# Batch 1's projections one round later, stacks cleared by transfers, two weighted sums on VectorE

## Chip, cores and metric

The kernel runs on one core of one Trainium2 chip. The metric is the device time of one execution in microseconds (us).

## What is computed

`x` has 8 batches of 512 tokens of 128 numbers, all float32. The reference is a "macaron": half an expert feed-forward, an attention, half an expert feed-forward, each on the normalized rows and added to `x`.

```python
x = x + 0.5 * ffn(layernorm(x))
x = x + attn(layernorm(x))
x = x + 0.5 * ffn(layernorm(x))
# ffn: logits = x @ Wg (8 experts); top 2, softmax of their logits as gates
#      sum of gate * (relu(x @ W1[e] + b1[e]) @ W2[e] + b2[e]) over the two (inner size 512)
#      + relu(x @ Ws1 + bs1) @ Ws2 + bs2                 (shared expert)
# attn: 16 heads of 8; softmax(q @ k.T / sqrt(8)) @ v, then @ Wo + bo
```

## The kernel before

All synchronization is written by hand: each engine runs its own list of instructions in order and waits on semaphores. Large products are made from a high and a low part of float32, three products each.

**First feed-forward.** Routing runs batch by batch beside the shared expert (`sh[0]`). Rows are scattered by GpSimd's indirect DMAs to `sorted_rows`, one region for each expert, after SP has filled the padding (`pads_in`). Then `ex[0]` works through 23 blocks of 512 rows (`*_blocks`). SP's queue loads a block's two weights and its rows, 0.79 MB, into one of two buffers (`load`, lines 826 to 837), once the block two before has been split up. TensorE turns the rows (L303), makes the four hidden groups and the four output groups, and the next block's rows are turned after the second group (`turn_x`). VectorE casts the first weight to its high part (L670), forms low parts (L691, L702, L707) and copies results out (L716, L718). GpSimd makes the low part of the second weight (L787), then issues the four indirect DMAs that send the rows of the block three before to `expert_rows` (L796). The result copy waits for the sends of two blocks before it.

**Clears.** Attention's k stack `k_st` lies in the same memory as `xT`, which the shared expert reads until `sh[0]["h_ps"]` reaches 32. It has 4 groups of 1 MiB, and `v_st` is 2 MiB. GpSimd clears them (L811, L814, L817) in its list of block work: group 0 in block 0, group 1 and `v_st` in block 1, the last two groups in blocks 21 and 22, behind the block's subtraction and sends.

**Attention** runs in rounds, `FIRST_ROUND` = -2 on. A round has 64 steps; in step s of round t TensorE makes the transposed scores of batch t (L944) and, 32 steps ahead, the plain scores whose maxima VectorE reduces (L935, L1096), ScalarE takes the exponentials (L1034), and every fourth step sums with v (L956). One PSUM bank serves everything small; `MISC` says which step does what for which batch: a turn of batch t+2's rows (`xT`, step 31), its projections q (35) and k (46), v of batch t+1 (29), transposed maxima (`nmaxT`, 6, 22, 39, 54), and others. Each of these waits until the one before it in `misc_before` has been read. q and k go through ScalarE (bias, L1059; high part, L1071) and VectorE (low part, L1148), then by SP to DRAM (`parts`, L1253, six stores) and back as stacks (`stack`, L1229 to L1235, six loads a group). So round -2 prepares batch 0, round -1 prepares batch 1 and holds the first 32 plain scores of batch 0, and round 0 is the first with transposed scores.

**Weighted sums.** The two expert rows of each token come back by `sp_pick` (L864). GpSimd multiplies them by the gates and adds them to `X` (L1197, L1200, L1202) for every batch of attention; VectorE then takes statistics (L454), GpSimd the reciprocal root (L471, L473), VectorE normalizes (L479). The last stage uses `dve_combine` on VectorE for the same sum (L760), eight operations a batch, of which the last four wait for the first.

Of the kernel before, what the change touches and what calls it, by code (L numbers as in the profile page):

```python
# [18 lines left out]
F32 = mybir.dt.float32  # L19
# [8 lines left out]
P = 128  # L28
# [26 lines left out]
def macaron(nc, x_in, Wq, bq, Wk, bk, Wv, bv, Wo, bo, Wg, W1, b1, W2, b2, Ws1, bs1, Ws2, bs2, out):  # L55
# [39 lines left out]
    with ctx:  # L95
# [115 lines left out]
        qk_out = sem("qk_out"); stack_const = sem("stack_const")  # L211
# [572 lines left out]
        def pool_blocks(pool, s, count):  # L784
            def w2(k, par):
                pool.wait_ge(s["w2_hi"], k + 1)
                pool.tensor_tensor(w2_lo[:, par, :, :].rearrange("p c d -> p (c d)"), w2_raw[:, par, :],  # L787
                                   w2_hi[:, par, :, :].rearrange("p c d -> p (c d)").bitcast(F32), ALU.subtract)\
                    .then_inc(s["w2_lo"], 1)

            def send(k, par, half):

                pool.wait_ge(s["rows"], 2 * (k + 1))
                alone(pool)
                for j in range(SUB):
                    pool.indirect_dma_start(ys, bass.IndirectOffsetOnAxis(ap=result_i[:, par, j:j + 1], axis=0),  # L796
                                            y_rows[:, par, j, 0:D], None).then_inc(s["stored"][par], 16)

            def body(k, par, half):
                if exists(k, count):  # L800
                    w2(k, par)
                if exists(k - 3, count):
                    send(k - 3, 1 - par, half - 2 + par)
                if s is ex[0] and isinstance(k, int) and k < count:

                    if k == 0:
                        pool.wait_ge(sh[0]["h_ps"], FC * NSH)
# [12 lines left out]


        def sp_blocks(sp, s, f, count):
# [16 lines left out]
            def body(k, par, half):  # L839
                load(k, par, half)  # L840

# [43 lines left out]

        def number(what, b, g):

            return G * b + g + 1 if what in ("nmaxT", "turn") else b + 1
# [5 lines left out]
        def misc_before(t, step):  # L894

            keys = sorted(MISC)
            i, u = keys.index(step), t
            while True:
                i -= 1
                if i < 0:  # L900
                    i, u = len(keys) - 1, (u - 1 if isinstance(u, int) else t - 1)
                    if isinstance(u, int) and u < FIRST_ROUND:
                        return None
                what, db, g = MISC[keys[i]]
                if present(u, what, db, g):
                    return what, number(what, u + db, g)
# [21 lines left out]
        def pe_attention(pe):  # L928
# [31 lines left out]
            def misc(t, par, step):  # L960
                what, db, g = MISC[step]
# [45 lines left out]
            def round_(t, par, half):  # L1007
                for s in range(STEPS):
# [10 lines left out]
                    if s in MISC and present(t, *MISC[s]):  # L1019
# [10 lines left out]
        def act_attention(act):  # L1030
# [10 lines left out]
            def misc(t, par, half, step):  # L1041
                what, db, g = MISC[step]
# [19 lines left out]
            def qk_parts(t, step):  # L1062
                what, db, g = MISC[step]
# [9 lines left out]
            def round_(t, par, half):  # L1073
                for s in range(STEPS):
# [7 lines left out]
                    if s in MISC and MISC[s][0] in ("ctxT", "v", "xT", "q", "k", "rT") and present(t, *MISC[s]):  # L1082
                        misc(t, par, half, s)
                    if s - 1 in MISC and present(t, *MISC[s - 1]):
# [6 lines left out]
        def dve_attention(dve):  # L1091
# [18 lines left out]
            def misc(t, par, half, step):  # L1110
                what, db, g = MISC[step]
# [39 lines left out]
            def round_(t, par, half):  # L1151
                for s in range(STEPS):
                    if exists(t + 2, BATCH):
                        if 4 * QT < s <= 5 * QT:
                            if s == 4 * QT + 1:
# [28 lines left out]
                    if s in MISC and MISC[s][0] not in ("ctxT", "v", "xT") and present(t, *MISC[s]):  # L1184
# [4 lines left out]
        def pool_attention(pool):  # L1189
            pool.sem_inc(kept, 1)  # L1190
            for t in range(FIRST_ROUND, ROUNDS):
                if t + 2 < BATCH:
                    b, rows = t + 2, picked[:, t % 2, :, :, :]
                    x = X[:, QT * b:QT * (b + 1), :]
                    gates = gate[:, :, QT * b:QT * (b + 1)].rearrange("p e q -> p q e")
# [3 lines left out]
                    pool.wait_ge(at["weighed"], 2 * b + 1)  # L1199
                    pool.tensor_tensor(x, x, rows[:, :, 0, :], ALU.add).then_inc(at["weighed"], 1)  # L1200
                    pool.wait_ge(at["weighed"], 2 * b + 2)
                    pool.tensor_tensor(x, x, rows[:, :, 1, :], ALU.add).then_inc(rt[0]["combined"], 2 * QT)  # L1202

# [11 lines left out]
        def sp_attention(sp):  # L1215
# [39 lines left out]
            def round_(t, par, half):  # L1255
                if exists(t + 2, BATCH) and (not isinstance(t, int) or t >= 0):
                    sp_pick(sp, 0, t + 2, par)
                for g in range(G):

                    b, of = (t, g + 3) if g == 0 else (t + 1, g - 1)  # L1260
                    if exists(b, BATCH):
                        stack(b, par if g == 0 else 1 - par, of)
                        if isinstance(t, int) and t == -1 and g == 1:
# [4 lines left out]
                if exists(t + 2, BATCH):  # L1268
# [5 lines left out]
            sp.wait_ge(at["init"], G + 2)  # L1274
# [46 lines left out]
        def _(pool):  # L1321
# [16 lines left out]
                               base=0, pattern=[[1, P]], channel_multiplier=-1).then_inc(pool_const, 1)  # L1338
            pool_route(pool)
# [30 lines left out]
        def _(act):  # L1370
# [4 lines left out]
            act.wait_ge(at["init"], G + 2)  # L1375
# [46 lines left out]
```

## Time and profile before

| | |
|---|---|
| median of 3 runs | 1094.21 us (1092.6 to 1096.94) |
| the profiled execution's own time | 1093.86 us |
| its span | 1092.1 us, granted TensorE clock 0.938 |
| TensorE (PE) busy | 945.1 us, 87% |
| VectorE (DVE) busy | 850.4 us, 78% |
| ScalarE (ACT) busy | 697.0 us, 64% |
| GpSimd (POOL) busy | 475.8 us, 44% |
| DMA | 105.35 MB, mean 96 GB/s |

Times in the trace count from the start of the span. The first expert stage runs from 116.64 (first load) to 304.38 (last send issued), attention from there to some 750 and the second feed-forward after it. In rows of the trace, L12 is line 12 of the kernel; "SPq" is a DMA issued from SP's queue; what stands in brackets is the idle time ahead of an instruction and what ended it.

### The profile page before, as it was taken

The page shows a single profiled execution, that of the slowest core. Times are in us where ns is not written, and L with a number is a line of the kernel's source. Part 1 is how long each engine was busy: PE and PEld are TensorE (multiplying, and loading weights), DVE is VectorE, ACT ScalarE, POOL GpSimd, SP SyncE. Part 2 cuts the span into 40 slices and gives each one's busy share as a digit, 9 for nine tenths or more (in the row PEclk, how much of TensorE's full clock was granted, in tenths as well). Part 3 has the DMA queues.
Part 4 walks back from the last instruction along what each step waited for, and adds up shares of the span by engine and source line. Part 5 has one row for each costly group of instructions (what it writes and reads, how often), then busy time and mean ns, then how long its engine had stood idle before and what let it go on. Part 6 is the DMA issues. An engine that isn't in the chain of part 4 may idle for free. (4 is left out here: it accounts for less than half of the span.)

```text
span 1092.1 us, 19272 instructions
## 1 busy us (share of the span) xinstructions
PE 945.1 (87%) x4864; PEld 619.9 (57%) x4864; DVE 850.4 (78%) x2133; ACT 697.0 (64%) x1232; POOL 475.8 (44%) x467
## 2 busy tenths in 40 slices
PE   2798589999515999999999899999996789999995
PEld 2576367777303555555555445555543567777774
DVE  5777589999415978888888789898963579999768
ACT  0456468888401476767675566766673478888784
POOL 2777358888850201111222204130304528888830
PEclk9999799999855899999999899999997789999999
DMA  6113335555113313131413114031100434545335
GB/s 183 48 48 130 108 111 157 157 159 157 39 55 106 113 36 112 31 101 36 133 35 95 57 35 131 29 103 36 56 3 23 152 108 155 154 154 154 100 95 163
DMA packets 86885, 105.35 MB, mean 96 GB/s; under 512 B 14552, under 2 KB 52568, under 8 KB 86808
## 3 DMA queue, kind: packets, MB, share of 16 engines
q1 hardware_dynamic: 76824, 83.90, 25.7%
q0 software_dynamic: 9984, 20.60, 5.7%
q8 instruction: 27, 0.44, 0.2%
q14 instruction: 50, 0.41, 0.1%
HBM read 62.41 MB, written 41.45 MB: 95 GB/s over the span
## 5 line engine op out<-in xcount | busy, mean ns | idle before, releaser
L1096 DVE TENSOR_REDUCE sb_nmax<-banks 128x1 f32<-128x512 f32 x512 | 331.2, 680 | 42.6 <-PE banks L935 35.8
L1034 ACT ACTIVATE sb_probs<-banks 128x512 f32<-128x512 f32 x320 | 179.0, 604 | 108.5 <-PE banks L944 103.5
L944 PE MATMUL banks<-sb_xb,sb_xT 128*128 128x512 f32 x512 | 228.6, 451 | 3.2 <-ACT sb_probs L1034 2.8
L935 PE MATMUL banks<-sb_xT,sb_xb 128*128 128x512 f32 x512 | 213.4, 423 | 16.1 <-DVE sb_nmax L1096 12.2
L796 POOL DMA_INDIRECT expert_rows<-sb_y_rows,sb_result_i x184 | 196.5, 1068 | 50.3 <-issue 49.7
L707 DVE TENSOR_TENSOR sb_h_lo<-banks,sb_h_hi 128x512 fp32r<-128x512 f32 x248 | 165.4, 686 | 45.3 <-ACT sb_h_hi L410 43.6
L944 PEld LDWEIGHTS banks<-sb_xb,sb_xT 128*128 128x128 f32 x512 | 96.5, 190 | 129.1 <-ACT sb_probs L1034 77.3
L410 ACT ACTIVATE sb_h_hi<-banks 128x512 fp32r<-128x512 f32 x248 | 148.7, 599 | 14.4 <-PE banks L297 2.5
L404 ACT ACTIVATE banks<-banks,sb_b_col 128x512 f32<-128x512 f32 x184 | 122.5, 666 | 30.4 <-PE banks L297 19.8
L935 PEld LDWEIGHTS banks<-sb_xT,sb_xb 128*128 128x128 f32 x512 | 99.8, 195 | 53.0 <-DVE sb_nmax L1096 36.3
L773 POOL DMA_INDIRECT sorted_rows<-sb_y_rows,sb_row_i x64 | 62.4, 975 | 94.1 <-DVE sb_row_i L542 76.8
L956 PE MATMUL banks<-sb_probs,sb_v_st 128*32 128x512 f32 x640 | 101.9, 604 | 0.1
L1034 ACT ACTIVATE sb_w_raw<-banks 128x512 f32<-128x512 f32 x128 | 73.0, 597 | 39.8 <-PE banks L944 35.9
L295 PE MATMUL banks<-sb_xb,sb_w_hi 128*128 128x512 f32 x184 | 85.7, 466 | 11.4 <-DVE sb_w_lo L691 5.8
L471 POOL TENSOR_SCALAR sb_vare<-sb_mv 128x4 f32<-128x4 f32 x24 | 5.6, 232 | 186.2 <-DVE sb_mv L464 186.1
L787 POOL TENSOR_TENSOR sb_w_lo<-sb_w_raw,sb_w_hi 128x512 fp32r<-128x512 f32 x46 | 59.8, 1299 | 56.5 <-DVE sb_w_hi L697 55.6
L773 POOL DMA_INDIRECT sorted_rows<-sb_xn,sb_row_i x64 | 62.9, 983 | 27.4 <-issue 17.9
L296 PE MATMUL banks<-sb_xb,sb_w_hi 128*128 128x512 f32 x184 | 74.1, 402 | 0.0
L297 PE MATMUL banks<-sb_xb,sb_w_lo 128*128 128x512 f32 x184 | 74.0, 402 | 0.0
L295 PE MATMUL banks<-sb_h_hi,sb_w_hi 128*128 128x512 f32 x184 | 73.0, 397 | 0.2 <-POOL sb_w_lo L787 0.2
L297 PE MATMUL banks<-sb_h_hi,sb_w_lo 128*128 128x512 f32 x184 | 72.7, 395 | 0.0
L296 PE MATMUL banks<-sb_h_lo,sb_w_hi 128*128 128x512 f32 x184 | 72.0, 391 | 0.0
(178 smaller groups left out, 1740.0 us busy)
## 6 DMA issues: line engine op xcount, KB each, us to landing
sb_w_raw<-in_L_ffn_W_dram SPq DMA_DIRECT2D x92, 256.0 KB
sb_x_rows<-sorted_rows SPq DMA_DIRECT2D x46, 260.0 KB
sb_picked<-expert_rows SPq DMA_DIRECT2D x16, 512.0 KB, 4.9
sb_xb<-q_stacks SPq DMA_DIRECT2D x32, 192.0 KB
sb_xT<-k_stacks SPq DMA_DIRECT2D x128, 48.0 KB
sorted_rows<-sb_no_tokens SPq DMA_DIRECT2D x16, 260.0 KB, 2.7
q_stacks<-sb_qk_hi SPq DMA_DIRECT2D x14, 256.0 KB
k_stacks<-sb_qk_hi SPq DMA_DIRECT2D x14, 256.0 KB
```

Source lines behind the costliest of these rows:

```text
L295: pe.matmul(o, wh, xh, start=first, stop=False)
L296: pe.matmul(o, wh, xl, start=False, stop=False)
L297: return pe.matmul(o, wl, xh, start=False, stop=last)
L404: act.activation(bank[:, H_BANK + c, :], bank[:, H_BANK + c, :], ACT.Relu, bias=bias)\
L410: act.activation(h_hi[:, c, :], bank[:, H_BANK + c, :], ACT.Copy).then_inc(s["h_hi"], 1)
L707: dve.tensor_tensor(h_lo[:, c, :], bank[:, H_BANK + c, :], h_hi[:, c, :].bitcast(F32), ALU.subtract)\
L773: pool.indirect_dma_start(xs, bass.IndirectOffsetOnAxis(ap=row_i[:, QT * b + t, j:j + 1], axis=0), rows[:, t, :], None).then_inc(s["scatte ...
L796: pool.indirect_dma_start(ys, bass.IndirectOffsetOnAxis(ap=result_i[:, par, j:j + 1], axis=0), y_rows[:, par, j, 0:D], None).then_inc(s["s ...
L935: pe.matmul(bank[:, S_BANK + third(par, j), :], q_st[:, g, qt * P:(qt + 1) * P], k_st[:, g, r, :], start=True, stop=True).then_inc(at["s_p ...
L944: pe.matmul(bank[:, ST_BANK + third(par, s), :], k_st[:, g, r, kt * P:(kt + 1) * P], q_st[:, g, :], start=True, stop=True).then_inc(at["st ...
L1034: act.activation(ring(s), bank[:, ST_BANK + third(par, s), :], ACT.Exp).then_inc(at["probs"], 1)
L1096: dve.tensor_reduce(nmax[:, g % 2, r:r + 1, qt], bank[:, S_BANK + third(par, j):S_BANK + third(par, j) + 1, :], AX.X, ALU.max, negate=True ...
```

## The change

1. `MISC` is replaced by `table(t)`: in round -1 a table without xT, q and k (`FIRST`, and the transposed maxima of batch 0's group 0 at step 50 in place of 54), in round 0 one that has batch 1's xT, q and k at steps 3, 9 and 13 beside batch 2's at 31, 35 and 46 (`SECOND`). SP's six stores for batch 1 move from the end of round -1 to round 0, ahead of batch 1's first stack.
2. The four groups of `k_st` are cleared by four DMAs from a zero row of `probs`, issued by SP right after the load of block 1. `v_st` is cleared by GpSimd at the head of its program.
3. The weighted sums of batches 0 and 1 are made by `dve_combine` on VectorE, in odd steps 1 to 15 of rounds -2 and -1. GpSimd does those of batches 2 to 7.

```diff
-        qk_out = sem("qk_out"); stack_const = sem("stack_const")
+        qk_out = sem("qk_out"); stack_const = sem("stack_const"); stack_zero = sem("stack_zero")
...
-                if s is ex[0] and isinstance(k, int) and k < count:
-
-                    if k == 0:
-                        pool.wait_ge(sh[0]["h_ps"], FC * NSH)
-                    if 2 <= k < count - 2:
-                        return
-                    g = k if k < 2 else k - count + 4
-                    pool.memset(k_st[:, g, :, :].bitcast(F32), 0.0).then_inc(at["init"], 1)
-
-                    if g == 1:
-                        pool.memset(v_st[:, :, :, :, :], 0.0).then_inc(at["init"], 1)
-                    if g == 3:
-                        pool.wait_ge(at["init"], 4)
-                        pool.memset(v_st[:, :, :, :, HD], 1.0).then_inc(at["init"], 1)
...
             def body(k, par, half):
                 load(k, par, half)
+                if s is ex[0] and isinstance(k, int) and k == 1:
+
+                    sp.wait_ge(sh[0]["h_ps"], FC * NSH)
+                    for g in range(G):
+                        sp.dma_start(k_st[:, g, :, :].bitcast(F32),
+                                     probs[:, 0, :].unsqueeze(1).to_broadcast([P, R, SEQ])).then_inc(stack_zero, 16)
...
+        LATE = ("xT", "q", "k")
+        FIRST = {k: v for k, v in MISC.items() if v[0] not in LATE and v != ("nmaxT", 1, 0)} | {50: ("nmaxT", 1, 0)}
+        SECOND = MISC | {3: ("xT", 1, 0), 9: ("q", 1, 0), 13: ("k", 1, 0)}
+
+        def table(t):
+            if isinstance(t, int) and t in (-1, 0):
+                return SECOND if t == 0 else FIRST
+            return MISC
...
-                        mm = pe.transpose(o[:, j * P:(j + 1) * P], xa[:, par, j, 0:D], ident[:, :])
+                        mm = pe.transpose(o[:, j * P:(j + 1) * P], xa[:, par if db % 2 == 0 else 1 - par, j, 0:D], ident[:, :])
...
                     if exists(t + 2, BATCH):
+                        early = isinstance(t, int) and t < 0
+                        if early and s % 2 and s < 4 * QT:
+                            dve_combine(dve, rt[0], t + 2, par, half + 1, s // 2)
                         if 4 * QT < s <= 5 * QT:
-                            if s == 4 * QT + 1:
+                            if s == 4 * QT + 1 and not early:
                                 dve.wait_ge(rt[0]["combined"], 2 * QT * (t + 3))
...
+                if 0 <= t and t + 2 < BATCH:
                     gates = gate[:, :, QT * b:QT * (b + 1)].rearrange("p e q -> p q e")
...
+                first, second = (isinstance(t, int) and t == u for u in (-1, 0))
                 for g in range(G):
 
+                    if second and g == 1:
+                        parts(1, 1)
...
-                if exists(t + 2, BATCH):
+                if exists(t + 2, BATCH) and not first:
 
                     parts(t + 2, par, 0, 1 if isinstance(t, int) and t == -2 else G)
...
-            sp.wait_ge(at["init"], G + 2)
+            sp.wait_ge(stack_zero, 16 * G)
...
+            pool.memset(v_st[:, :, :, :, :], 0.0).then_inc(at["init"], 1)
+            pool.wait_ge(at["init"], 1)
+            pool.memset(v_st[:, :, :, :, HD], 1.0).then_inc(at["init"], 1)
             pool_route(pool)
```

Everywhere else `MISC` becomes `table(t)`, and GpSimd's waits on `weighed` count from round 0.

## Rows read from the trace of the kernel before

**Rows 1.** The page: busy us, share of the span and instructions of each engine

```profile
PE 945.1 (87%) x4864; PEld 619.9 (57%) x4864; DVE 850.4 (78%) x2133; ACT 697.0 (64%) x1232; POOL 475.8 (44%) x467
```

**Rows 2.** The page, groups by line: busy us, mean ns | idle before

```profile
L796 POOL DMA_INDIRECT expert_rows<-sb_y_rows,sb_result_i x184 | 196.5, 1068 | 50.3 <-issue 49.7 <-DVE sb_y_rows L718 0.3
...
L670 DVE CAST sb_w_hi<-sb_w_raw 128x512 fp32r<-128x512 f32 x46 | 51.9, 1127 | 8.0 <-DMA sb_w_raw<-in_L_ffn_W_dram 7.9
```

**Rows 3.** Order of time, GpSimd, end of the first expert stage (start us, us)

```profile
280.29 1.83 POOL L811 MEMSET sb_xT<- 128x2048 f32 x1
...
288.31 1.82 POOL L811 MEMSET sb_xT<- 128x2048 f32 x1
...
290.47 0.96 POOL L796 DMA_INDIRECT expert_rows<-sb_y_rows,sb_result_i  x1
...
304.38 0.95 POOL L796 DMA_INDIRECT expert_rows<-sb_y_rows,sb_result_i  x1 [0.30 <-issue]
```

**Rows 4.** Order of time, start of the first expert stage, VectorE, GpSimd, TensorE

```profile
133.38 6.29 DVE L670 CAST sb_w_hi<-sb_w_raw 128x512 fp32r<-128x512 f32 x1
...
135.81 3.51 POOL L814 MEMSET sb_v_st<- 128x4096 f32 x1
...
141.29 0.50 PE L295 MATMUL banks<-sb_xb,sb_w_hi 128*128 128x512 f32 x1 [4.79 <-DVE sb_w_lo L691]
...
145.75 0.60 PE L303 MATMUL banks<-sb_ident,sb_x_rows 128*128 128x128 f32 x4
```

**Rows 5.** Order of time, head of attention

```profile
310.57 1.91 POOL L1197 TENSOR_TENSOR sb_picked<-sb_picked,sb_gate 128x1024 f32<-128x1024 f32 x1 [5.24 <-DMA sb_picked<-expert_rows]
...
315.36 0.87 DVE L454 BATCH_NORM_STATS2 sb_bn<-sb_X 128x6 f32<-128x128 f32 x4 [17.95 <-POOL sb_X L1202]
```

**Rows 6.** Order of time, VectorE, the round ahead (round -1)

```profile
344.17 0.69 DVE L1148 TENSOR_TENSOR sb_qk_lo<-banks,sb_qk_hi 128x512 fp32r<-128x512 f32 x1 [3.05 <-ACT sb_qk_hi L1071]
344.77 6.66 DVE L1096 TENSOR_REDUCE sb_nmax<-banks 128x1 f32<-128x512 f32 x11
353.55 0.69 DVE L1148 TENSOR_TENSOR sb_qk_lo<-banks,sb_qk_hi 128x512 fp32r<-128x512 f32 x1 [2.12 <-ACT sb_qk_hi L1071]
```

**Rows 7.** Order of time, TensorE, round 0: steps 13, 17, 31, 33 and 53

```profile
373.66 0.50 PE L944 MATMUL banks<-sb_xb,sb_xT 128*128 128x512 f32 x1
...
376.71 0.50 PE L944 MATMUL banks<-sb_xb,sb_xT 128*128 128x512 f32 x1
...
388.80 0.60 PE L1001 MATMUL banks<-sb_ident,sb_x_rows 128*128 128x128 f32 x4
...
390.79 0.50 PE L944 MATMUL banks<-sb_xb,sb_xT 128*128 128x512 f32 x1
...
410.08 0.50 PE L944 MATMUL banks<-sb_xb,sb_xT 128*128 128x512 f32 x1
```

**Rows 8.** Order of time, SP's queue: block 1's last and block 2's first load

```profile
120.53 0.45 SPq L836 DMA_DIRECT2D sb_w_raw<-in_L_ffn_W_dram  x1
126.22 0.33 SPq L832 DMA_DIRECT2D sb_w_raw<-in_L_ffn_W_dram  x1
```

**Rows 9.** Windows: busy us by engine, granted clock, DMA share, GB/s

```profile
19.00:21.00 2.00, 1.12 (x6) 0.71 (x4) 1.34 (x7) 0.00 (x0) 0.00 (x0) 1.00 1.05 403
124.00:126.00 2.00, 1.87 (x5) 1.52 (x6) 0.45 (x2) 0.10 (x1) 1.46 (x2) 0.50 0.04 11
128.00:130.00 2.00, 1.42 (x6) 0.76 (x5) 1.90 (x3) 1.97 (x4) 0.00 (x0) 0.98 0.98 306
142.00:146.00 4.00, 4.00 (x14) 3.13 (x13) 2.72 (x6) 1.92 (x3) 1.28 (x1) 0.61 0.00 0
```

**Rows 10.** DMA issues: KB each, median us to landing

```profile
sorted_rows<-sb_no_tokens SPq DMA_DIRECT2D x1, 1820.0 KB, 8.3
```

**Rows 11.** Order of time, GpSimd, first stage

```profile
24.73 1.23 POOL L773 DMA_INDIRECT sorted_rows<-sb_xn,sb_row_i  x1 [8.75 <-DMA sorted_rows<-sb_no_tokens]
```

**Rows 12.** Order of time, VectorE, last stage: the eight sums of a batch

```profile
1066.70 2.18 DVE L760 SCALAR_TENSOR_TENSOR sb_X<-sb_picked,sb_gate,sb_X 128x128 f32<-128x128 f32 x8
```

More of the change, by code:

```diff
@@ L894, in misc_before @@
         def misc_before(t, step):
-            keys = sorted(MISC)
+            keys = sorted(table(t))
             i, u = keys.index(step), t
@@ L900, in misc_before @@
                 if i < 0:
-                    i, u = len(keys) - 1, (u - 1 if isinstance(u, int) else t - 1)
+                    u = u - 1 if isinstance(u, int) else t - 1
                     if isinstance(u, int) and u < FIRST_ROUND:
                         return None
-                what, db, g = MISC[keys[i]]
+                    keys = sorted(table(u))
+                    i = len(keys) - 1
+                what, db, g = table(u)[keys[i]]
                 if present(u, what, db, g):
@@ L960, in misc @@
             def misc(t, par, step):
-                what, db, g = MISC[step]
+                what, db, g = table(t)[step]
                 b = t + db
@@ L1018, in round_ @@
                             context(b, of_par, q - 2)
-                    if s in MISC and present(t, *MISC[s]):
+                    if s in table(t) and present(t, *table(t)[s]):
                         misc(t, par, s)
@@ L1041, in misc @@
             def misc(t, par, half, step):
-                what, db, g = MISC[step]
+                what, db, g = table(t)[step]
                 b = t + db
@@ L1062, in qk_parts @@
             def qk_parts(t, step):
-                what, db, g = MISC[step]
+                what, db, g = table(t)[step]
                 b = t + db
@@ L1080, in round_ @@
                         prob(t, par, s)
-                    if s in MISC and MISC[s][0] in ("ctxT", "v", "xT", "q", "k", "rT") and present(t, *MISC[s]):
+                    if s in table(t) and table(t)[s][0] in ("ctxT", "v", "xT", "q", "k", "rT") and present(t, *table(t)[s]):
                         misc(t, par, half, s)
-                    if s - 1 in MISC and present(t, *MISC[s - 1]):
+                    if s - 1 in table(t) and present(t, *table(t)[s - 1]):
                         qk_parts(t, s - 1)
@@ L1110, in misc @@
             def misc(t, par, half, step):
-                what, db, g = MISC[step]
+                what, db, g = table(t)[step]
                 b = t + db
@@ L1183, in round_ @@
                             max_parts(ahead, of // (QT * R))
-                    if s in MISC and MISC[s][0] not in ("ctxT", "v", "xT") and present(t, *MISC[s]):
+                    if s in table(t) and table(t)[s][0] not in ("ctxT", "v", "xT") and present(t, *table(t)[s]):
                         misc(t, par, half, s)
@@ L1198, in pool_attention @@
                         .then_inc(at["weighed"], 1)
-                    pool.wait_ge(at["weighed"], 2 * b + 1)
+                    pool.wait_ge(at["weighed"], 2 * t + 1)
                     pool.tensor_tensor(x, x, rows[:, :, 0, :], ALU.add).then_inc(at["weighed"], 1)
-                    pool.wait_ge(at["weighed"], 2 * b + 2)
+                    pool.wait_ge(at["weighed"], 2 * t + 2)
                     pool.tensor_tensor(x, x, rows[:, :, 1, :], ALU.add).then_inc(rt[0]["combined"], 2 * QT)
+                if t + 2 < BATCH:
                     pool_rstd(pool, at, t + 2, t % 2)
@@ L1262, in round_ @@
                         stack(b, par if g == 0 else 1 - par, of)
-                        if isinstance(t, int) and t == -1 and g == 1:
+                        if first and g == 1:
                             parts(0, 0, 1, G)
@@ L1374, in _ @@
             act.wait_ge(dve_const, DVE_CONSTS)
-            act.wait_ge(at["init"], G + 2)
+            act.wait_ge(at["init"], 2)
             act_attention(act)
```

## The prediction

> **What bounds the kernel now.** I began with the page: TensorE is busy 87% of the span [rows 1], but a share says nothing of a place, so I read the places that the edits touch. First GpSimd in the first expert stage (groups by line, then its order of time). A send is a DMA issue of 1.07 us, a block has four of them and a subtraction, and they follow each other without a pause: the stage ends when GpSimd has issued its last send at 304.38 [rows 2, 3]. Two clears of 1.8 us stand in that queue near its end [rows 3]. Then the start of the stage, where something odd stands: a cast on VectorE (about 1.1 us elsewhere) takes 6.29 us and ends just after GpSimd's clears end, and TensorE idles 4.79 us for the subtraction behind it [rows 4]. Then the head of attention: from the landing of the picked rows to the first statistics (310.57 to 315.36) only GpSimd works [rows 5]. In the round ahead VectorE's reductions set the pace and stop twice for batch 1's q and k [rows 6]. From round 0 on TensorE is the pace; it has no gaps [rows 7].
>
> **The change, part by part, on the profiled execution (span 1092.1, own time 1093.86).**
>
> *Clears leave GpSimd's tail.* One takes 1.8 us from 280.29 on; the other, with the small one behind it, stands between 288.31 and the next send at 290.47, 2.16 us [rows 3]. Without them twelve sends come forward by 1.8 + 2.1 = 3.9 us. A block's result copy needs only that the sends of two blocks before it have landed, so the queue stays full. Nothing covers the clears, as no other engine issues sends. Gain 3.9; lower bound 2.1, if block 22's subtraction has to wait for VectorE's cast in place of the first clear.
>
> *Clears leave the stage's start.* The cast that was held (133.38 to 139.67) would end near 134.5: 5.2 us of VectorE, and of that TensorE's 4.79 us of idle time [rows 4].
>
> *But four transfers of 1 MiB come in, on the queue that loads the blocks.* They are issued as soon as block 1's load is out (120.53 + 0.45), since what they wait for, the shared blocks, is done by then. Block 2's load is issued at 126.22 as before [rows 8], but behind 4.19 MB on the same queue. What was ahead of them has drained at 124: 11 GB/s from there [rows 9]. The trace has no large transfer from SBUF to SBUF. Nearest are 403 GB/s (2 KB rows from SBUF to DRAM with the queue full) and 306 GB/s (a block's load from DRAM) [rows 9]; and the whole 1820 KB fill landed 8.3 us after its issue, 224 GB/s with its latency in it [rows 10]. I take 400, as the source is on chip in the first: 10.5 us. Then block 2's 0.79 MB at 306 GB/s is 2.6 us, and I allow 0.8 us for its end to be seen: block 2 has landed at L = 137.9. At 306 GB/s L is 141.1, at 224 it is 146.1.
>
> What is queued behind it: VectorE stops at the cast for block 2, TensorE at the turn of block 2's rows, so the second half of block 1 is done after L and not, as before, beside the held cast. From L: the turn 1.1; four groups of three products, 4.3, at the low clock, which this stretch had too after its idle time (0.61 granted [rows 9]); then 2.8 for the four groups to the next turn. That turn stands at L + 8.2, against 145.75 before [rows 4]. So this place moves by L - 137.5: +0.4 at 400 GB/s, +3.6 at 306, +8.6 at 224. The 5 us of the held cast are paid again as a wait for data. GpSimd's full queue starts one block later and passes all of it on. If the transfers cost nothing it would be -5.
>
> The page "DMA: Bandwidth & Descriptors" of the Trainium skill (Queues, rings and completion order) says that each DMA engine consumes its descriptors in ring order, a rule that speaks against this change. The same page (Where 436 GB/s comes from) gives 435 GB/s as the ceiling between SBUF and SBUF; an estimate by that page is 9.6 us for the four, 0.9 us less than the figure that I use.
>
> *The clear of the value stack goes to the head.* It is 3.8 us on GpSimd, ahead of its first work on batch 0, and going by the held cast it may hold VectorE's small casts there as well. But GpSimd itself stands idle for 8.75 us before its first scatter, at 24.73, for the padding fill to land [rows 11], and what it does from there is what the stage waits for. Late by at most 3.8 with 8.75 of cover: cost 0; 3.8 if the cover were gone.
>
> *First two weighted sums on VectorE.* Eight dependent operations take 2.18 us in the last stage [rows 12], against 4.79 from the landing to the first statistics [rows 5]: gain 2.6 for batch 0, all of it on the path. Batch 1's eight stand behind batch 0's low part of k and end before batch 0's first stack is there: 0; 2.2 if they did not.
>
> *Batch 1's turn, q and k move from the round ahead to round 0.* In the round ahead eleven reductions take 6.66 us back to back [rows 6]. VectorE stood still 3.05 us and then worked 0.69 us for q, and 2.12 + 0.69 us for k [rows 6]: 6.55, about 6.4 without the overlap with neighbours. All of that leaves. I take 0.3 off, since with the pause gone the reductions may catch up with the second stack's landing. Gain 6.1. SP's six stores leave this round as well; nothing waited for them.
>
> In round 0 the three come to steps 3, 9 and 13, where TensorE has no gaps. Four plain steps take 376.71 - 373.66 = 3.05; the twenty from 390.79 to 410.08, which hold q, k, one turn and one transposition of maxima, take 19.29 against 15.25, 4.04 more. The turn of the rows is 0.6 [rows 7]. The other turn is of the same form, so q and k cost 2.8 to 4.0. With 0.4 to 0.6 for the turn of the rows the bounds are 3.2 and 4.6; since the three stand closer here (four steps apart and not eleven), so that one waits for the other's low part, 3.8, and 5.0 as the upper end. SP's six stores now stand between the maxima of step 6 and batch 1's first stack: k is ready some 3 us after step 13, stores 4, landing 2, stack 2.3 and its landing 2, so 13 us after step 13; scores want it at step 32, which is 15 us and the added 4 later. Behind them in the queue are the maxima of step 22, which need not wait. Cost 0, with some 6 us of slack. Net: -6.1 + 3.8 = -2.3.
>
> **Sum.** -3.9 + 0.4 + 0 - 2.6 - 2.3 = -8.4. The profiled execution goes to 1085.5 by its own time and 1083.7 by its span. It lies 0.35 under the median of the runs, so the predicted median is 1094.2 - 8.4 = 1085.8.
>
> **Rivals.**
>
> *A. Forecast.* The transfers run at 350 GB/s or more and only take the place of the held cast: 1083 to 1088. Chance 0.56.
>
> *B. The four transfers are slower than that,* 222 to 310 GB/s. For it: each row is read and written in the same memory, which no row shows. Against: 306 and 403 are both reached with one end there. The start then gives +3.6 to +8.6 and not +0.4: 1089 to 1094. Chance 0.20.
>
> *C. The move gives nothing.* Round 0 stalls as long as the round ahead did: the low parts wait for ScalarE, which has exponentials in between, while reductions that TensorE needs are queued behind them on VectorE. For it: the three are bunched in ten steps. Against: twenty steps with both cost 4.04. Then -2.3 becomes 0 to +2: 1088 to 1090. Chance 0.13.
>
> *D. Slower than before: block 2 starves.* Its price is 4.19 MB over the rate, less 10.5 us. Below 222 GB/s it is more than the 8.4 us that the whole gives. At half the load's rate, 153 GB/s, the four take 27.4 us: +17, 1103. Against it: only that the rows above are faster. Chance 0.06.
>
> *E. The transfers cost nothing,* because block 2's load passes them. Then the held cast's 5 us come on top: 1080. Against it: the load is issued when they are under way, on the same queue. Chance 0.05.
>
> 0.5% is 5.5 us, about what a measurement of this kernel can tell from no change, so the bounds are 1088.7 and 1099.7. Faster: A, E and a fourth of B and C, 0.69. Same: the rest of B and C, 0.25. Slower: D, 0.06. The range may leave out 0.2: 1082 to 1092 takes in A, C and B down to 250 GB/s.
>
> **What would show it.** In the profile after: the cast for block 2 in its usual 1.1 us, but with some 4 us of idle time ahead of it that block 2's load ends (over 8: B or D; none: E). No clear among GpSimd's last sends. Eight weighted sums in 2.2 us before the first statistics. From the first scores to the first transposed scores some 20 us and not 26, and 3 to 5 us more for the first twenty steps of round 0. The prediction is wrong if round 0 loses over 5 us, or if the wait for block 2 passes 12.

## The result, and the profile after

The changed kernel takes 1086.22 us (median of four runs, 1085.54 to 1087.52); the kernel before, measured beside it, 1093.77 (1092.6 to 1096.94). The ratio is 0.9928, 95% interval [0.9903, 0.9952]: 7.9 us faster, interval 5.2 to 10.6. The forecast was 1085.8, 8.4 us faster. The span of the profiled execution went from 1092.1 to 1085.0. The page, busy time by engine, beside [rows 1]:

```profile
PE 943.5 (87%) x4864; PEld 618.3 (57%) x4864; DVE 851.7 (78%) x2149; ACT 696.3 (64%) x1232; POOL 460.0 (42%) x457
```

This page could not have told where 7 us went; four marks in the order of time can. They are the issues on SP's queue of block 0's load and of the first picked rows, and TensorE's first transposed score of round 0 and that of its step 22 (start us):

| from, to | before | after | difference | forecast |
|---|---|---|---|---|
| start to block 0's load | 116.64 | 117.81 | +1.17 | 0 |
| to the picked rows: first expert stage | 306.62 | 304.72 | -3.07 | -3.5 |
| to the first transposed score: head of attention, round ahead | 363.63 | 353.27 | -8.46 | -8.7 |
| to that of step 22: where round 0 takes in batch 1's work | 380.32 | 374.08 | +4.12 | +3.8 |
| to the end of the span | 1092.1 | 1085.0 | -0.86 | 0 |

TensorE's rows around the round ahead, first those of the kernel before, then those of the changed kernel:

```profile
337.80 2.37 PE L935 MATMUL banks<-sb_xT,sb_xb 128*128 128x512 f32 x4 [2.94 <-DMA sb_xT<-k_stacks]
...
363.63 0.63 PE L944 MATMUL banks<-sb_xb,sb_xT 128*128 128x512 f32 x1
```

```profile
333.66 9.55 PE L938 MATMUL banks<-sb_xT,sb_xb 128*128 128x512 f32 x16 [6.11 <-DMA sb_xT<-k_stacks]
...
353.27 0.40 PE L947 MATMUL banks<-sb_xb,sb_xT 128*128 128x512 f32 x1
```

From the first plain score to the first transposed one it is 19.61 us against 25.83.

Nothing in the edits explains the first and the last line of the table. The first scatter waits for the padding fill as before [rows 11], which landed 1.1 us later in this execution:

```profile
25.81 1.23 POOL L773 DMA_INDIRECT sorted_rows<-sb_xn,sb_row_i  x1 [9.55 <-DMA sorted_rows<-sb_no_tokens]
```

**Start of the first expert stage**, in order of time; the rows beside [rows 4] and [rows 8]:

```profile
117.81 0.37 SPq L817 DMA_DIRECT2D sb_w_raw<-in_L_ffn_W_dram  x1
...
122.19 4.62 SPq L830 DMA_DIRECT2D sb_xT<-sb_probs  x4
...
129.99 0.35 SPq L817 DMA_DIRECT2D sb_w_raw<-in_L_ffn_W_dram  x1
...
130.53 1.14 SPq L819 DMA_DIRECT2D sb_x_rows<-sorted_rows  x1
...
131.77 1.29 SPq L821 DMA_DIRECT2D sb_w_raw<-in_L_ffn_W_dram  x1
...
139.67 0.63 DVE L670 CAST sb_w_hi<-sb_w_raw 128x512 fp32r<-128x512 f32 x1 [4.19 <-DMA sb_w_raw<-in_L_ffn_W_dram]
139.69 1.12 PE L303 MATMUL banks<-sb_ident,sb_x_rows 128*128 128x128 f32 x4 [5.41 <-DMA sb_w_raw<-in_L_ffn_W_dram]
...
147.46 0.60 PE L303 MATMUL banks<-sb_ident,sb_x_rows 128*128 128x128 f32 x4
```

The cast for block 2 is short again, and 4.19 us of idle time stand ahead of it, ended by block 2's load. The next turn is at 147.46; counted from block 0's load that is 29.65 us, and 29.11 before. One stall took the place of the other, at this turn. The same stretch by windows: columns from:to, length, busy us (instructions) of PE, PEld, DVE, ACT and POOL, granted clock, DMA share, GB/s:

```profile
126.00:130.00 4.00, 4.00 (x13) 3.17 (x13) 1.68 (x3) 2.99 (x5) 0.81 (x1) 0.52 1.05 391
130.00:134.00 4.00, 3.51 (x16) 2.47 (x14) 3.71 (x9) 2.96 (x6) 0.17 (x1) 1.00 1.04 385
134.00:138.00 4.00, 0.28 (x2) 0.00 (x0) 0.69 (x1) 1.28 (x3) 1.09 (x1) 0.83 1.05 339
138.00:142.00 4.00, 2.31 (x8) 2.02 (x9) 1.16 (x2) 1.09 (x2) 0.00 (x0) 0.50 0.56 176
142.00:146.00 4.00, 4.00 (x16) 3.23 (x15) 2.93 (x6) 2.84 (x5) 0.00 (x0) 0.81 0.00 0
```

The transfers move 385 to 391 GB/s and fill the DMA engines (share 1.04 and 1.05). TensorE is idle for 5.41 us, and in the window in which it starts again the granted clock is 0.50, its 1.2 GHz level.

**GpSimd's tail**, beside [rows 3]: no clear is in it any more, and its last send is

```profile
302.47 0.95 POOL L796 DMA_INDIRECT expert_rows<-sb_y_rows,sb_result_i  x1 [0.30 <-issue]
```

**Head of attention and round ahead**, VectorE, beside [rows 5] and [rows 6]:

```profile
308.71 2.19 DVE L760 SCALAR_TENSOR_TENSOR sb_X<-sb_picked,sb_gate,sb_X 128x128 f32<-128x128 f32 x8 [13.18 <-DMA sb_picked<-expert_rows]
311.05 0.87 DVE L454 BATCH_NORM_STATS2 sb_bn<-sb_X 128x6 f32<-128x128 f32 x4 [0.15 <-DVE sb_X L760]
...
325.34 2.18 DVE L760 SCALAR_TENSOR_TENSOR sb_X<-sb_picked,sb_gate,sb_X 128x128 f32<-128x128 f32 x8
...
334.50 9.66 DVE L1099 TENSOR_REDUCE sb_nmax<-banks 128x1 f32<-128x512 f32 x16 [2.83 <-PE banks L938]
...
344.83 1.89 DVE L1099 TENSOR_REDUCE sb_nmax<-banks 128x1 f32<-128x512 f32 x3 [0.26 <-PE banks L938]
...
346.84 7.84 DVE L1099 TENSOR_REDUCE sb_nmax<-banks 128x1 f32<-128x512 f32 x13
...
363.89 0.69 DVE L1151 TENSOR_TENSOR sb_qk_lo<-banks,sb_qk_hi 128x512 fp32r<-128x512 f32 x1 [1.86 <-ACT sb_qk_hi L1074]
...
368.32 0.69 DVE L1151 TENSOR_TENSOR sb_qk_lo<-banks,sb_qk_hi 128x512 fp32r<-128x512 f32 x1 [1.35 <-ACT sb_qk_hi L1074]
```

From the landing to the first statistics it is 2.34 us (4.79 before). The thirty-two reductions of the round ahead run from 334.50 to 354.68 with one pause of 0.26: 20.2 us against 26.4. The two low parts of batch 1 stand in round 0 now, each after a wait for ScalarE.

### The profile page after: what moved, and what is told of

Its sections match the earlier page's. It is cut to its first block and busy times, and to the rows that moved or that the text cites. A ratio compares the mean times of both kernels' runs of the same rounds, so it can differ in the third digit from the quotient of the medians.

```text
span 1085.0 us, 19281 instructions
## 1 busy us (share of the span) xinstructions
PE 943.5 (87%) x4864; PEld 618.3 (57%) x4864; DVE 851.7 (78%) x2149; ACT 696.3 (64%) x1232; POOL 460.0 (42%) x457
## 5 line engine op out<-in xcount | busy, mean ns | idle before, releaser
L404 ACT ACTIVATE banks<-banks,sb_b_col 128x512 f32<-128x512 f32 x184 | 122.7, 667 | 26.4 <-PE banks L297 14.0
```

Of the source, the lines that this page charges most:

```text
L404: act.activation(bank[:, H_BANK + c, :], bank[:, H_BANK + c, :], ACT.Relu, bias=bias)\
```

## The experiments

All were timed beside the kernel before: the changed kernel in one session, the four rows below it in a second, the last four in a third. So two rows are compared by their ratios, and a difference of two of them is uncertain by some 2.5 to 4.5 us. "Stage" below is the time from the issue of block 0's load to that of the first picked rows. "Late" and "behind block 1" say where the clearing transfers stand.

| kernel | ratio, 95% interval | us against before | stage |
|---|---|---|---|
| before | | | 189.98 |
| changed | 0.9928 [0.9903, 0.9952] | -7.9 | 186.91 |
| move only | 0.9979 [0.9964, 0.9994] | -2.3 | 191.27 |
| sums only | 0.9984 [0.9967, 1.0] | -1.8 | 190.90 |
| clears only | 0.9978 [0.9964, 0.9993] | -2.4 | 188.98 |
| changed, transfers late | 0.9889 [0.9871, 0.9907] | -12.1 | 181.02 |
| changed, six MiB | 0.9983 [0.9963, 1.0003] | -1.9 | 193.35 |
| before, values cleared at the head | 0.9952 [0.9932, 0.9972] | -5.3 | 185.61 |
| changed, two and two | 0.9876 [0.9842, 0.9909] | -13.6 | 179.68 |
| late, even steps | 0.9897 [0.9864, 0.993] | -11.3 | 180.89 |

The stage is the same code in before, move only and sums only (189.98 to 191.27), and in changed and clears only (186.91, 188.98): it differs by up to 2 us between executions of the same work. A part of that is the clock after the stall: from 142 to 146 us it was 0.81 in changed and 0.59 in clears only, whose next turn came 1.26 us later.

The stage can be parted at the turn behind the stall. From there to the last send it is 158.63, 158.90, 158.76 and 159.06 us in the four kernels that have the clears in GpSimd's tail (before, move only, sums only, values cleared at the head), and 155.01, 155.82, 155.05 and 155.11 in four that don't and have no more than two transfers there (changed, clears only, six MiB, two and two). This measures the tail by itself: 3.6 us.

### The three parts alone

**Move only:** the kernel before with only this,

```
+        LATE = ("xT", "q", "k")
+        FIRST = {k: v for k, v in MISC.items() if v[0] not in LATE and v != ("nmaxT", 1, 0)} | {50: ("nmaxT", 1, 0)}
+        SECOND = MISC | {3: ("xT", 1, 0), 9: ("q", 1, 0), 13: ("k", 1, 0)}
...
+                    if second and g == 1:
+                        parts(1, 1)
...
-                if exists(t + 2, BATCH):
+                if exists(t + 2, BATCH) and not first:
```

> The kernel before with the move of batch 1's turn, q and k alone (clears and weighted sums as before). My theory: the round ahead loses VectorE's two pauses (about 6 us), round 0 gains 3.2 to 5.0 us, net -1.9 to -2.3 us against the kernel before, 1091.5 to 1092. Rival C (the move gives nothing): 0 to +2 us, 1094 to 1096.

Measured: -2.3 us (interval -3.9 to -0.7), the forecast of the move (-2.3). From the picked rows to the first transposed score it took 51.15 us against 57.01 before (-5.9); from there to step 22 20.99 against 16.69 (+4.3). These two give -1.6.

**Sums only:**

```
+                        early = isinstance(t, int) and t < 0
+                        if early and s % 2 and s < 4 * QT:
+                            dve_combine(dve, rt[0], t + 2, par, half + 1, s // 2)
...
+                if 0 <= t and t + 2 < BATCH:
                     (GpSimd's product and two sums)
```

> The kernel before with the first two weighted sums on VectorE alone. My theory: -2.4 to -2.6 us against the kernel before (4.79 us from landing to first statistics become 2.2), batch 1's sums cost nothing. Rival: batch 1's eight operations delay the first scores, and the gain is under 0.5 us.

Measured: -1.8 us (-3.6 to 0). Picked rows to first transposed score 54.91 against 57.01: -2.1. At batch 0's statistics 2.45 us are won, so batch 1's sums cost next to nothing.

**Clears only:**

```
-                    pool.memset(k_st[:, g, :, :].bitcast(F32), 0.0)      (four, one per turn)
-                    pool.memset(v_st[:, :, :, :, :], 0.0)                (behind block 1)
+                    for g in range(G):                                   (SP, behind block 1's load)
+                        sp.dma_start(k_st[:, g, :, :].bitcast(F32),
+                                     probs[:, 0, :].unsqueeze(1).to_broadcast([P, R, SEQ]))
+            pool.memset(v_st[:, :, :, :, :], 0.0)                        (program's head)
```

> The kernel before with the change of the clears alone: k stack by four transfers after block 1's load, value stack at the head. My theory: -3.6 us at the tail of the first expert stage and about +0.5 at its start, so -2.5 to -3.5 us against the kernel before. In the trace the first scatter comes at 24.7 if the head costs nothing; should it come near 25.8, as in the changed kernel, the clear at the head (or what it does to the padding fill) costs 1.1 us, and the total is near -2.

Measured: -2.4 us (-3.9 to -0.8), forecast -3.5. The test for the head does not tell: the first scatter is at 25.52 here, but at 25.50 and 25.56 in move only and sums only, which have no clear at the head, and at 24.73 in late, even steps, which has one. Its trace has the changed kernel's picture at the start of the stage:

```profile
139.32 0.63 DVE L670 CAST sb_w_hi<-sb_w_raw 128x512 fp32r<-128x512 f32 x1 [4.65 <-DMA sb_w_raw<-in_L_ffn_W_dram]
...
148.13 0.60 PE L303 MATMUL banks<-sb_ident,sb_x_rows 128*128 128x128 f32 x4
```

The three parts add up to -6.5 and the whole measured -7.9. The intervals allow that they simply add; they touch different places.

### Where the clearing transfers stand

**Transfers late:** the changed kernel, one condition.

```
-                if s is ex[0] and isinstance(k, int) and k == 1:
+                if s is ex[0] and isinstance(k, int) and k == count - 1:
```

> The changed kernel with the four transfers issued after block 22's load in place of block 1's. If the wait at block 2 comes from these transfers standing ahead of block 2's load in the same queue, it goes (no idle time ahead of the cast for block 2), and the time falls by 5 to 6 us to about 1081, 13 us under the kernel before. If block 2's wait has another cause, or the stage's end is set by something else, it stays within 1 us of the changed kernel (1086). If the transfers disturb the sends at the stage's end, the last send comes later by up to 10 us after its forecast and the gain goes.

Measured: -12.1 us against before. In its order of time:

```profile
133.97 1.03 DVE L670 CAST sb_w_hi<-sb_w_raw 128x512 fp32r<-128x512 f32 x1
...
139.50 0.60 PE L303 MATMUL banks<-sb_ident,sb_x_rows 128*128 128x128 f32 x4
```

Neither stall is there: no idle time, no held cast, and the turn of the next block is 22.36 us after block 0's load, against 29.11 before and 29.65 in the changed kernel. So at this turn the two stalls cost 6.8 and 7.3 us. The stage is 5.9 us shorter than the changed kernel's (181.02, 186.91), and the kernel 4.2 by the two ratios (0.9 to 7.5).

The stage wins less than the turn because the four transfers cost something at the other end too. They fill the DMA engines while GpSimd's sends are under way (266 to 278), and VectorE's copy of a result, which waits for earlier sends to land, stands still for them; the next subtraction on GpSimd then waits for VectorE (windows with the columns of those above, then two rows):

```profile
266.00:270.00 4.00, 3.70 (x21) 2.82 (x20) 4.00 (x8) 3.30 (x7) 3.51 (x4) 1.00 1.04 399
270.00:274.00 4.00, 4.00 (x19) 3.29 (x18) 2.74 (x5) 2.32 (x4) 3.09 (x4) 1.00 1.04 380
274.00:278.00 4.00, 4.00 (x21) 3.18 (x20) 2.68 (x6) 3.88 (x7) 2.34 (x3) 1.00 1.02 363
```

```profile
274.33 0.17 DVE L716 CAST sb_result_i<-sb_result 128x4 uint32<-128x4 f32 x1 [1.59 <-DMA expert_rows<-sb_y_rows,sb_result_i]
...
275.51 1.28 POOL L787 TENSOR_TENSOR sb_w_lo<-sb_w_raw,sb_w_hi 128x512 fp32r<-128x512 f32 x1 [1.44 <-DVE sb_w_hi L697]
```

From the turn to the last send it takes 156.41 us (156.26 in late, even steps, where the copy waits 0.80), against 155.0 to 155.8 with no transfers or two there: about 1 us.

**Six MiB:** the changed kernel with the value stack cleared by two more transfers behind the four.

```
+                    for kp in range(2):
+                        sp.dma_start(v_st[:, kp, :, :, :] (as 2048 columns),
+                                     probs[:, 0, :].unsqueeze(1).to_broadcast([P, R, SEQ]))
...
-            pool.memset(v_st[:, :, :, :, :], 0.0)      (program's head; the ones are set by GpSimd before attention)
```

> The changed kernel with six MiB instead of four written ahead of block 2's load: v_st's two MiB come by two more transfers of the same form behind the four, and its clear at the program's head goes (the ones are set by GpSimd as it enters the attention). Theory (block 2's load stands behind the clearing transfers in the queue and these move at about 400 GB/s): two MiB more are 5.2 us, block 2's weights land and the whole kernel ends 4.5 to 5.5 us later than in the changed kernel, about 1091.5 us. Rival (a load's packets share the DMA engines with the clearing transfers as equals, or the one step of slack in the blocks' pipeline takes most of it): 0 to 2.5 us later. If the transfers' own rate is 300 GB/s and not 400: 7 us later.

Measured: -1.9 us against before, so 6.0 us behind the changed kernel by the two ratios (expected 4.5 to 5.5; the intervals leave 2.5 to 9.5). Block 2's cast in its order of time:

```profile
144.69 0.62 DVE L670 CAST sb_w_hi<-sb_w_raw 128x512 fp32r<-128x512 f32 x1 [9.94 <-DMA sb_w_raw<-in_L_ffn_W_dram]
```

Its windows, with the columns of those above:

```profile
130.00:134.00 4.00, 3.08 (x13) 2.17 (x12) 3.02 (x8) 3.14 (x7) 0.86 (x1) 1.00 1.05 387
134.00:138.00 4.00, 0.00 (x0) 0.00 (x0) 0.69 (x1) 0.59 (x2) 0.40 (x1) 0.74 1.04 386
138.00:142.00 4.00, 0.00 (x0) 0.00 (x0) 0.00 (x0) 0.00 (x0) 0.00 (x0) 0.50 1.03 348
```

The wait for block 2 is 9.94 us and not 4.19, 5.75 more, for 2.10 MB more, which at 387 GB/s take 5.4 us. Two transfers more ahead of it, their time later.

Where does it wait? Mostly on SP: the first issue of block 2's load ends 17.2 us after block 0's load in this kernel (134.11) and 12.5 in the changed one (130.34), so 4.6 of the 5.9 us by which the cast is later (27.74 and 21.86) have passed before the load is in the queue. But once issued it still waits. From the end of that issue to the cast it is 9.33 us in the changed kernel and 10.58 here, where block 0's takes 4.26 and 4.42. From block 0's load to 130.34 the DMA engines of the changed kernel moved 3.90 MB (201 GB/s to 122, 367 from there), and those of this one 5.50 MB to 134.11 (202 and 370). Less the loads of two blocks that leaves an estimated 1.9 and 2.4 MB of the clearing transfers still to move. At 387 GB/s these take 4.8 and 6.1 us, and added to block 0's time 9.1 and 10.5, within 0.3 of both. So the load waited for all that was left ahead of it; that a load which shares the engines would have been there sooner is argued and not run.

**Two and two:** two transfers behind block 1's load, two behind block 22's.

```
+                if s is ex[0] and isinstance(k, int) and k in (1, count - 1):
...
+                    for g in ((0, 1) if k == 1 else (2, 3)):
```

> The changed kernel with two of its four clearing transfers behind block 1's load and two behind block 22's. Theory (the delay of block 2 is the queue ahead of its load, 1 MiB each at 400 GB/s = 2.6 us): two MiB less ahead of it give 5.2 us of the weights' landing back, more than the 4.2 us that VectorE waited, so block 2's cast waits for its load under 1 us and the kernel ends within 1 us of the one with all four late (1082 to 1083 us in the same runs). Rival (the gain of the late version came from the four being out of the stage between the shared feed-forward and block 1 as such, by the slower issues on the SP queue or the writes' share of the memory): half of the gain, about 1084 us.

Measured: -13.6 us (-17.3 to -10.0), not to be told from the late version's -12.1, though the lowest ratio of all. Its stage is the shortest too (179.68): it has neither the wait for block 2 nor the late version's wait for the sends. Block 2's load is issued at 126.83 again, and its cast:

```profile
134.00 1.25 DVE L670 CAST sb_w_hi<-sb_w_raw 128x512 fp32r<-128x512 f32 x1
...
139.78 0.60 PE L303 MATMUL banks<-sb_ident,sb_x_rows 128*128 128x128 f32 x4
```

Its windows show TensorE busy throughout, at the full clock, where the changed kernel's stops:

```profile
130.00:134.00 4.00, 3.16 (x15) 2.42 (x15) 3.95 (x9) 3.83 (x7) 0.54 (x1) 1.00 0.53 165
134.00:138.00 4.00, 4.00 (x21) 3.27 (x20) 4.00 (x7) 3.44 (x8) 0.74 (x1) 1.00 0.49 141
138.00:142.00 4.00, 4.00 (x24) 3.31 (x22) 3.12 (x8) 3.97 (x7) 1.29 (x1) 1.00 0.26 63
```

Two MiB ahead of block 2 cost nothing that shows: the next turn is 22.32 us after block 0's load, with none there it was 22.36. The next two cost 5.7 us by the two ratios (changed against this, 1.2 to 10.2) and 7.3 at the turn, the two after them 6.0 and 6.4.

### What the held cast cost before

**Values cleared at the head:** the kernel before, the value stack's clear moved, and with it the small one that sets its ones.

```
-                    if g == 1:
-                        pool.memset(v_st[:, :, :, :, :], 0.0).then_inc(at["init"], 1)
...
+            pool.memset(v_st[:, :, :, :, :], 0.0).then_inc(at["init"], 1)      (program's head)
```

> The kernel before with one edit: v_st's clear and its ones go from GpSimd's turn behind block 1 to the program's head; the four clears of k_st stay with GpSimd where they were. Theory (a VectorE cast that overlaps a GpSimd clear is held until it ends, and the large clear of v_st sets that of the cast at 133.38): the held cast (6.29 us) falls by about v_st's own clear of 3.5 us to some 2.8 us, the turn of block 3 comes up to 2 us earlier, and as the two clears behind blocks 21 and 22 stay, the end moves by no more than that: -0.5 to -2 us. Rival 1 (the cast before was covered, and only the two late clears cost): 0, within 0.5 us of the kernel before. Rival 2 (the head is on the path and its clear costs the 2.5 us by which VectorE's first cast is held): 1 to 2.5 us slower.

Measured: -5.3 us (-7.4 to -3.1). The expected -0.5 to -2 was far too little, though the rows behave as the theory had it:

```profile
134.24 2.52 DVE L670 CAST sb_w_hi<-sb_w_raw 128x512 fp32r<-128x512 f32 x1
...
134.60 1.81 POOL L811 MEMSET sb_xT<- 128x2048 f32 x1
...
141.26 0.60 PE L303 MATMUL banks<-sb_ident,sb_x_rows 128*128 128x128 f32 x4
```

The cast is held until the clear that overlaps it ends: 136.76 here with the clear's end at 136.41; before, 139.67 with that of the value clear at 139.32 [rows 4]. Both times it ends 0.35 us later. I had counted only 2 us of this as visible at the next turn, but that turn is 24.31 us after block 0's load and not 29.11. Of these 4.8 us the cast's earlier end gives 3.2 (19.81 against 23.03 after block 0's load). The other 1.6 fit the clock, as TensorE does not fall idle: 4 us at 0.61 lose 4 x 0.39 = 1.6, an estimate from the windows. The kernel before has in this stretch

```profile
138.00:142.00 4.00, 0.71 (x3) 0.56 (x4) 4.00 (x5) 0.00 (x0) 1.33 (x1) 0.96 0.02 9
```

and behind it a clock of 0.61 [rows 9]; this one has

```profile
138.00:142.00 4.00, 3.61 (x18) 3.00 (x19) 3.78 (x8) 2.51 (x5) 1.29 (x1) 1.00 0.15 56
142.00:146.00 4.00, 4.00 (x21) 3.31 (x20) 3.86 (x9) 3.52 (x7) 0.00 (x0) 1.00 0.67 180
```

This one move gives more than all the clears' edits of the change together (-5.3 against -2.4, though the interval of the difference, 0.2 to 5.5, nearly reaches nothing), because it removes most of one stall and brings no other.

### What round 0 pays for

**Late, even steps:** the late version with the three projections two steps from each neighbour.

```
-        SECOND = MISC | {3: ("xT", 1, 0), 9: ("q", 1, 0), 13: ("k", 1, 0)}
+        SECOND = MISC | {4: ("xT", 1, 0), 8: ("q", 1, 0), 12: ("k", 1, 0)}
```

> The kernel with all four clearing transfers late, and batch 1's three projections at steps 4, 8 and 12 of round 0 instead of 3, 9 and 13, so that each lies two steps from its neighbours in the one scratch bank. Theory (round 0's cost of 3.85 us is the transposes and the q and k matmuls on TensorE themselves, 0.6 + 2 x 0.6 x 2 and their handovers, with no wait for the bank): same within 1 us. Rival (a part of it is TensorE waiting for the bank between 9 and 10 and between 13 and 14): 1 to 2 us faster than with 3, 9, 13.

Measured: -11.3 us against -12.1 with steps 3, 9 and 13: not to be told apart. In the traces the even spacing is the slower one: from the first transposed score to step 22 it takes 22.39 us against 21.06. So the forecast's reason for adding to the bare instructions, that three in ten steps stand too close, finds no support. Nor does the theory above, that the cost is the matmuls alone. What else the cost is can be read from TensorE's and VectorE's rows of the changed kernel:

```profile
365.24 0.50 PE L938 MATMUL banks<-sb_xT,sb_xb 128*128 128x512 f32 x1 [0.28 <-DVE sb_nmax L1099]
369.67 0.50 PE L938 MATMUL banks<-sb_xT,sb_xb 128*128 128x512 f32 x1 [0.26 <-DVE sb_nmax L1099]
371.29 0.50 PE L938 MATMUL banks<-sb_xT,sb_xb 128*128 128x512 f32 x1 [0.29 <-DVE sb_nmax L1099]
```

These are plain scores that wait for a reduction to free their bank. VectorE has stood still 1.86 and 1.35 us for ScalarE's high parts of q and k, with the reductions behind them in its list. Step by step against the kernel before (transposed score to transposed score), steps 9 and 10 take 0.84 us more, which are q's matmuls; steps 13 and 14 take 1.39 more, 0.84 for k's matmuls (taken as q's) and 0.55 of waiting; steps 17 to 20 take 1.56 more, all waiting. So of 3.8 us some 1.7 are the matmuls and some 2.1 waits for VectorE. The turn at step 3 costs little: TensorE waits for VectorE there anyway, and the first six steps take 0.26 us more.

In the version with even steps the rows are

```profile
356.53 0.69 DVE L1151 TENSOR_TENSOR sb_qk_lo<-banks,sb_qk_hi 128x512 fp32r<-128x512 f32 x1 [2.39 <-ACT sb_qk_hi L1074]
...
362.15 0.69 DVE L1151 TENSOR_TENSOR sb_qk_lo<-banks,sb_qk_hi 128x512 fp32r<-128x512 f32 x1 [2.54 <-ACT sb_qk_hi L1074]
```

```profile
357.87 0.49 PE L938 MATMUL banks<-sb_xT,sb_xb 128*128 128x512 f32 x1 [1.31 <-DVE sb_nmax L1099]
...
363.59 0.47 PE L938 MATMUL banks<-sb_xT,sb_xb 128*128 128x512 f32 x1 [1.34 <-DVE sb_nmax L1099]
```

In the late version with steps 3, 9 and 13 VectorE's two stops are 1.86 and 1.36 us, and TensorE's three waits 0.28 each. With even steps VectorE stands still longer and TensorE waits longer: the cost follows VectorE's stops for ScalarE, not the distance between the three.

## Why the prediction was right, and where its steps were not

- **Clears out of the tail, -3.9.** Block 21's and 22's clears are gone. From the turn behind the stall to the last send it takes 3.6 us less without them (means of four executions each, 158.84 and 155.25). The forecast was 0.3 too large. The whole stage gained 3.07 where -3.5 had been forecast, and clears only gained 2.4 by its runs.
- **The held cast goes, the transfers bring a wait of the same size: +0.4.** Measured +0.54 at the next turn, where two misses nearly cancel: block 2 was there 0.6 us later than forecast, and from there to the turn it took 7.8 us and not 8.2 (8.8 and 8.3 in clears only and six MiB). The two halves were tested apart: the value clear behind block 1 cost 4.4 to 5.7 us of the stage (185.61 against 189.98 to 191.27), and taking the transfers away gives 5.9 (181.02 against 186.91).
- **Rate, 400 GB/s taken.** 385 to 391 in the windows. By it block 2 lands at 137.9 on the clock of the kernel before; it landed at 139.67 less 1.17, 138.5. The slower rate accounts for some 0.3 of these 0.6 us (4.19 MB at 385 to 391 GB/s and not 400). The forecast also had wrong when block 2's load is issued: not "at 126.22 as before" but at 129.99 to 131.77, as SP was held up while the large transfers were queued. The load waited behind them all the same, so the miss cost little.
- **Order in the queue.** The wait grows by the time of what is queued ahead (0, 4.19 and 9.94 us of idle time before the cast with two, four and six MiB), a good part of it as SP's own delay, and what is left when the load is issued goes first. By the rule in the Trainium skill's "DMA: Bandwidth & Descriptors" (Queues, rings and completion order), that each DMA engine consumes its descriptors in order, this is what has to be seen; the traces agree.
- **The head clear, 0.** With a clear at the head block 0's load is issued at 117.81, 117.22, 117.14, 117.46, 116.95 and 116.69 (changed, clears only, late, two and two, values at the head, even steps), without at 116.64, 117.28, 117.31 and 116.95 (before, move, sums, six MiB). The two groups overlap, so no cost shows. VectorE's first cast is held there too, for 2.48 us, and batch 0's statistics start at 6.90 and not 4.30, but the fill's landing covers it: [9.55 <-DMA] where it was 8.75.
- **Weighted sums, -2.6.** 2.45 in the trace; by the part alone 2.1 in its trace and 1.8 by its runs.
- **Round ahead, -6.1.** The table's -8.46 less the 2.45 of the sums is -6.0; move only -5.9; from the first plain to the first transposed score -6.2. This term was right, and for its reason.
- **Round 0, +3.8.** 4.12, and 4.30 with the move alone. The size is nearly right, the reason was not: the 3.8 was put between two bounds because the three stand close, and half of the cost is TensorE waiting for reductions that stand behind VectorE's stops for ScalarE. That is the mechanism of rival C, which the forecast wrote down and gave 0.13. It was at work, at a smaller price. That the move gives nothing at all is excluded by its interval, -3.9 to -0.7, only narrowly. The slack for batch 1's stacks was there: its first group has been issued by 375.97, and the first plain score that needs it runs at 383.28 without a wait.
- **Rivals B and D** needed a rate under 310 GB/s; it was 385. **E**, the load passes the transfers, did not happen, but its price can be checked: it gave 1080 for a kernel without that wait. The late version measured 12.1 under the kernel before, about 1082, and two and two 13.6, about 1080.5.

The sum was 8.4 and 7.9 was measured. In the two profiled executions it was 7.1: the three terms of the table miss by 1.0 us together, all to the same side, and the lines that belong to no edit (+1.17, -0.86) add 0.3. The measured interval is 5.2 to 10.6. The hit within half a microsecond is therefore luck in part; what the runs bear out is the sign and rough size of each term.

The largest thing was seen but not used: the forecast says that the 5 us of the held cast "are paid again as a wait for data". Whoever reads that has the better kernel at hand: put the transfers where they stand ahead of no load that is needed soon. The forecast priced that wait at 5 us. The traces have 7.3 us at the turn and 5.9 to 7.2 for the stage, with the slow clock behind the stall in it; by the runs it is 4.2 or 5.7, too uncertain to correct the 5.

## What to carry to other kernels

A clear that moves from an engine to a DMA queue has to be placed by what is loaded next on that queue: bytes ahead over the measured rate, less the slack of the next load. Here two MiB were free and each two more cost some 6 us. Four at the other end were not quite free either, as they held up the sends. Splitting them over the two places, or putting all late, made kernels 13.6 and 12.1 us faster than the first, where the change was 7.9; the runs do not tell these two apart. When an edit removes one stall and the time hardly moves there, look in the same few microseconds for the one that took its place, and price a stall of TensorE with the low clock behind it. And a sum that comes out right does not show that its reasons were: look for the waits in the place itself.

## What the runs showed of the hardware

- SP's issues take longer when much is queued. Two of the 1 MiB issues take 1.40 us together in two and two, the four of the changed kernel 4.62. Block 2's load then begins at 129.99, though what it waits for was done when two and two issued it at 126.83, and its second and third issue take 1.14 and 1.29 us where those of block 1 took 0.39 and 0.45. With six MiB it begins at 132.58, and its three issues take 1.53, 1.11 and 1.97 us.
- A transfer from SBUF to SBUF in rows of 2 KB moves 385 to 391 GB/s with the DMA engines full of it. The four late ones hold up GpSimd's indirect sends: VectorE waits 1.59 us for one to land.
- A VectorE cast that overlaps GpSimd's clears is held to their end: 136.76 for a clear that ends at 136.41, 6.35 at the head for one that ends at 6.33 (2.82 + 3.51). In the kernel before it did not get in between two of them either: 139.67, with the second's end at 139.32 [rows 4]. It does not have to start behind them: its row starts at 133.38, before the first clear (134.07), while GpSimd's subtraction runs (132.84 to 134.13), and beside a subtraction alone it takes 1.03 us and not 0.6 (133.97 in the late version). The Trainium skill's "SBUF — State Buffer" (Terms) has VectorE and GpSimd share a pair of ports that one of them holds for a whole instruction while the other blocks; the traces agree that the cast is held to the end, and here the hold went over more than one instruction.
